# Attention kernel: the order of TensorE's matmuls in the first half of each step, with the first pass and the second pass alternating

**Profile.** One profiled execution on the slowest core, in us unless ns is written; L12 is line 12 of the kernel. 1 busy time (PEld: TensorE's weight loads), 2 busy tenths in 40 slices (PEclk: granted clock), 3 DMA queues, 4 the chain that ended last, 5 costly groups with the idle time before them and its releaser, 6 DMA issues. The chain is left out here.

```text
span 2878.9 us, 65522 instructions
## 1 busy us (share of the span) xinstructions
PE 2811.3 (98%) x26880; PEld 1283.4 (45%) x26880; DVE 2597.8 (90%) x2708; ACT 2407.9 (84%) x4424; POOL 484.5 (17%) x494
## 2 busy tenths in 40 slices
PE   8989999999999999999999999999999999999987
PEld 5544344444444444444444444444444444445665
DVE  1359999999999999999999999999999999965776
ACT  2218899999999999999999999999999999995443
POOL 3000111111111111111111111111111111013443
PEclk9999999999999999999999999999999999999999
DMA  6666333333333333333333333333333333233441
GB/s 196 205 210 200 109 98 95 99 101 100 102 102 100 100 101 104 103 103 102 98 100 102 92 101 99 101 99 103 102 100 100 103 103 104 85 100 111 123 133 50
DMA packets 210334, 319.40 MB, mean 111 GB/s; under 512 B 32832, under 2 KB 141888, under 8 KB 201568
## 3 DMA queue, kind: packets, MB, share of 16 engines
q1 hardware_dynamic: 210048, 315.39, 36.0%
HBM read 204.68 MB, written 111.15 MB: 110 GB/s over the span
## 5 line engine op out<-in xcount | busy, mean ns | idle before, releaser
L628 DVE TENSOR_REDUCE b_chunk_max<-pair 128x1 f32<-128x1024 f32 x2048 | 2363.4, 1216 | 49.2 <-PE pair L501 40.8
L592 ACT ACTIVATE b_probs<-pair 128x512 f32<-128x512 f32 x4096 | 2217.2, 595 | 162.0 <-PE pair L518 45.3
L529 PE MATMUL pair<-b_probs,b_v 128*32 128x256 f32 x16384 | 1310.4, 391 | 5.0
L518 PE MATMUL pair<-b_q,b_k 54*128 54x512 f32 x4096 | 1258.7, 538 | 4.9 <-issue 4.7
L501 PE MATMUL pair<-b_k,b_q 54*128 54x512 bf16 x4096 | 796.4, 387 | 12.2 <-DVE b_chunk_max L628 11.3
L518 PEld LDWEIGHTS pair<-b_q,b_k 54*128 54x128 f32 x4096 | 666.3, 190 | 31.5 <-issue 14.4
L501 PEld LDWEIGHTS pair<-b_k,b_q 54*128 54x128 bf16 x4096 | 194.7, 92 | 854.2 <-issue 836.4
L529 PEld LDWEIGHTS pair<-b_probs,b_v 128*32 128x32 f32 x16384 | 324.4, 108 | 518.5 <-issue 272.6
L678 POOL TENSOR_TENSOR b_neg_parts<-b_neg_max,b_zeros 128x16 fp32r<-128x16 f32 x64 | 14.2, 222 | 2073.2 <-DVE b_neg_max L617 2073.2
L1050 ACT ACTIVATE b_probs<-pair,c_b_col 128x512 f32<-128x512 f32 x128 | 77.5, 686 | 61.4 <-PE pair L1011 60.2
L245 DVE TENSOR_TENSOR a_v<-pair,a_bv_rows 128x256 f32<-128x256 f32 x64 | 24.0, 418 | 92.2 <-PE pair L203 79.3
(11 more groups left out here) (52 smaller groups left out, 879.7 us busy)
## 6 DMA issues: line engine op xcount, KB each, us to landing
fine_parts<-b_fine SPq DMA_DIRECT2D x64, 512.0 KB, 13.2
b_k<-fine_parts SPq DMA_DIRECT2D x128, 256.0 KB
rows<-a_full SPq DMA_DIRECT2D x16, 1024.0 KB
b_row<-rows SPq DMA_DIRECT2D x64, 256.0 KB, 12.2
coarse_parts<-b_coarse SPq DMA_DIRECT2D x64, 256.0 KB, 8.7
v_rows<-a_v SPq DMA_DIRECT2D x4, 4096.0 KB, 24.2
b_q<-coarse_parts SPq DMA_DIRECT2D x128, 128.0 KB
b_k<-coarse_parts SPq DMA_DIRECT2D x128, 128.0 KB
```

The source lines that it names most:

```text
L518: nc.tensor.matmul(banks[bank_of[head, b]], exact(k2[par][a:a + R2, t * P:(t + 1) * P]), exact(q2[par][a:a + R2, j // 2 * N:(j // 2 + 1) * ...
L529: last = nc.tensor.matmul(banks[out_bank[head]][32 * j:32 * j + VW, half * VH:(half + 1) * VH], v2[head % 2][:, t * VW:(t + 1) * VW], prob ...
L592: nc.scalar.activation(probs[:, t % PR, j * N:(j + 1) * N], banks[bank_of[head, b]], ACT.Exp).then_inc(block_read, 1)
L628: nc.vector.tensor_reduce(chunk_max[head % 2][:, c:c + 1], scores1[c % 2][:, :], AX.X, ALU.max).then_inc(chunk_read, 1)
```

**Old kernel.**

- time before, median of 3 runs: 2878.74 us (2877.51 to 2880.23)
- time of the profiled execution: 2880.74 us
- its span: 2878.9 us
- mean granted clock of TensorE: 0.994
- PE busy: 2811.3 us (98%)
- DVE busy: 2597.8 us (90%)
- ACT busy: 2407.9 us (84%)
- PE, values (L529), 16384 matmuls: 1310.4 us, mean 391 ns
- PE, blocks (L518), 4096 matmuls: 1258.7 us, mean 538 ns
- PE, first pass (L501), 4096 matmuls: 796.4 us, mean 387 ns
- DVE, chunk maxima (L628), 2048: 2363.4 us, mean 1216 ns
- ACT, exponentials (L592), 4096: 2217.2 us, mean 595 ns

**Task.**

```python
Q, K, V = (x @ Wq + bq), (x @ Wk + bk), (x @ Wv + bv)      # split in 16 heads of 16
scores = einsum('bqhd,bkhd->bhqk', Q, K) * Hd ** (-0.5) + slopes[:, None, None] * (k - q)
attn = softmax(scores, axis=-1)
out = einsum('bhqk,bkhd->bqhd', attn, V).reshape(B, S, D)
x = layernorm(x + out @ Wo + bo)
x = layernorm(x + (gelu(x @ U1 @ V1 + b1) @ U2) @ V2 + b2)
```

**Modification.** In the first half of each step the chunk's two matmuls and the half's two blocks are issued in another order: the chunk's matmul on the rows from 64, the first block (rows from 0), the chunk's matmul on the rows from 0, the second block (rows from 64). Before, both of the chunk's matmuls came first. The second half keeps chunk, then blocks. In both halves the chunk's matmul on the rows from 64 now comes before the one on the rows from 0. The number and the operands of all matmuls stay as they were.

```diff
--- before.py
+++ after.py
@@ -491,16 +491,21 @@
 
             @block.tensor
             def _(pe):
-                def pass1_chunk(head, c):
+                def pass1_chunk(head, c, between=None):
 
                     t, keys, par = c // 2, c % 2 * CHUNK, head % 2
                     if c == 0:
                         pe.wait_ge(pass1_in[par], landed(head, LOADS1))
                     pe.wait_ge(chunk_read, head * CH + (c + 1))
-                    for i, a in enumerate((0, 64)):
-                        last = nc.tensor.matmul(scores1[c % 2][:, i * N:(i + 1) * N], q1[par][a:a + R1, t * P:(t + 1) * P],
+                    def part(i):
+                        a = 64 * i
+                        return nc.tensor.matmul(scores1[c % 2][:, i * N:(i + 1) * N], q1[par][a:a + R1, t * P:(t + 1) * P],
                                                 k1[par][a:a + R1, keys + i * N:keys + (i + 1) * N], start=True, stop=True)
-                    last.then_inc(chunk_made, 1)
+
+                    part(1)
+                    if between is not None:
+                        between()
+                    part(0).then_inc(chunk_made, 1)
 
                 def wait_bank(user):
 
@@ -539,9 +544,12 @@
                         elif head > 0:
                             values(head - 1, NT + t - LAG, half)
                         beyond, c = divmod(2 * t + FIRST + half, CH)
-                        if head + 1 + beyond < BH:
-                            pass1_chunk(head + 1 + beyond, c)
-                        block_of(head, t, 2 * half)
+                        if half == 0 and head + 1 + beyond < BH:
+                            pass1_chunk(head + 1 + beyond, c, lambda: block_of(head, t, 2 * half))
+                        else:
+                            if head + 1 + beyond < BH:
+                                pass1_chunk(head + 1 + beyond, c)
+                            block_of(head, t, 2 * half)
                         block_of(head, t, 2 * half + 1)
 
                 def chunk_pair(b, tile=None, group=None):
```

**Predicted.** TensorE was taken to pace the kernel at 2.30 us a step; 0.08 us of exposed load less 0.06 us of bank wait, times 1,024 steps, gave about 20 us slower: 2897 us predicted, range 2845 to 2965.

**Effect.** Slower: a run takes 1.2% more time than it did.

The changed kernel takes 2914.4 us (median of four runs, 2912.69 to 2918.19) against 2878.95 us before: a ratio of 1.012, 95% interval 1.0108 to 1.0133, or 35.5 us slower.

A forecast was written before the change was run, and what follows sets the result against it.

The forecast's parts named there:

- The net: Sum per step in the steady part: 0.08 us lost less 0.06 us gained, 0.02 us a step, about 20 us slower.
- The exposed load: First block's weight load, no longer hidden behind a first-pass matmul on its rows: 0.08 us, within 0.10 to 0.18 less overlap.
- The bank's wait: First half: second block's load waits for ScalarE to free its bank; should vanish, gaining at most 0.06 us a step.
- The subtraction 0.08 - 0.06: Per step: 0.08 us for the first block's unhidden load less 0.06 us for the second block's vanished wait, 0.02 us slower.
- VectorE's pace and the later chunk: VectorE needs 2.26 us a step, below the step; the first half's chunk, up to 0.3 us later, is covered by buffer slack.
- The strongest way to the other side: Load overlaps completely, bank's wait goes, VectorE's 2.26 us a step and small work per head set the pace: 2845 us.
- The chance of 0.38 for a faster kernel: Whole kernel: chance 0.38 of being faster, beside 0.12 within 0.2% and 0.50 slower.

**Why the prediction was right, and where its terms were off.**

The main cause: in the changed first half a block opens its group of rows, and its float32 weight load (0.183 us) runs with nothing ahead of it to hide it, where before a first-pass matmul with a bfloat16 load (0.092 us) opened the rows and hid the block's load behind its own stream. A first-pass matmul then has to follow the block on the same rows, and the second block ends only after that, 0.034 us behind it (0.776 against 0.742 us into the half). TensorE's own time for such a half rises from 1.12 to 1.23 us. With only that load cut to 32 columns (0.102 us; 96 of the block's 128 keys are left out), the changed kernel took 2876.7 us instead of 2914.4, and the same cut in the kernel before changed nothing (2879.8 us against 2880.9 beside it).

How the load was hidden before is seen at one moment of that kernel's timeline, 1401.06 us. The block's load (PEld L518) starts with the first-pass matmuls (L501), one of which is on the same rows:

```profile
1400.92 0.39 PE L501 MATMUL pair<-b_k,b_q 54*128 54x512 bf16 x2
1400.92 0.20 PEld L518 LDWEIGHTS pair<-b_q,b_k 54*128 54x128 f32 x1
1400.96 0.57 PE L518 MATMUL pair<-b_q,b_k 54*128 54x512 f32 x1
```

The other part of the edit, the chunk's matmul on the rows from 64 ahead of the one on the rows from 0, stands alone in the second half, which stayed at 1.12 us.

Point by point:

- **The direction and the size.** 2897 us had been predicted, likeliest slower, range 2845 to 2965. It was 2914.4 us. (The prediction's own sum gives 2899; 2897 is 2 us off it.) The net had been put at 0.02 us a step; the steps that make up most of a head measured 0.050 us (2.300 to 2.350).
- **The exposed load** had been taken at 0.08 us, within 0.10 to 0.18 us less some overlap. It was the mis-sized term: the first half became 0.110 us longer than the half that its bank didn't lengthen (1.118 to 1.228), and the second half 0.111 us when it was given the mixed order too (3029.4 us in all). About 0.08 us of that goes with the load's length, as the cut shows (1.228 to 1.149 us with the exponentials shortened too, so that the bank wasn't in the way). Of the other 0.03 us, 0.010 is the rest of the difference between the loads (0.102 to 0.092 us). So what exposure costs is mostly the difference of two loads, since the rows had to be opened by some load before, too. The remaining 0.02 us can be placed, but its cause was not isolated: the block that opens the rows is made (its semaphore is set) 0.326 us after the end of its load, where the first-pass matmul took 0.316 us, and a first-pass matmul is made 0.233 us behind a block, where a block was made 0.220 us behind a first-pass matmul. A small cost of the two kinds of streams side by side would fit and isn't excluded.
- **The bank's wait** had been said to vanish, for a gain of 0.06 us a step. Its size was about right: with exponentials of 384 instead of 512 columns (a quarter of the probabilities is left out) the steps of the kernel before that VectorE didn't hold fell from 2.300 to 2.244 us. The whole kernel fell to 2833.9 us, but of the 0.72 us a head that this is, 0.33 lie in two steps at a head's start. But the mechanism was wrong. The bank came free as late as ever (0.142 us into the first half against 0.138), and the second block's load still waited for it. The wait was covered by the longer chain (weight load, first block, first-pass matmul) in front of the second block: the half is as long as the longer of the two, 1.185 us by the bank and 1.228 us by the chain. With the load cut alone, 1.185 us showed. With the exponentials cut alone, 1.228 us stayed (2908.6 us). With both cut, it was 1.149 us (2834.9 us). The subtraction 0.08 - 0.06 works only where the chain is the longer of the two: then 0.110 less the 0.064 us that the wait had cost (1.182 to 1.118) is the measured 0.046 us. So the wrong mechanism didn't show in the number.
- **The start of a head** wasn't in the sum. There the order before had lost 0.15 and 0.14 us in two steps, and the new one loses less, so that a head gained back 0.23 us, 14 us in all. Without that, 0.050 us a step in 1,024 steps would be 51 us. With 384-column exponentials these steps of the changed kernel are as long as all others (2.356 and 2.344 us), so they hang on ScalarE. That the forecast came within 18 us is in part luck: the load was put 0.03 us a step too low, some 30 us, and the start of a head, left out, gave 14 us back.
- **VectorE's pace and the later chunk** were judged rightly. The chunk is made 0.33 us later in the first half, but the buffer that it goes into had been read 0.35 us before the half began (0.62 before the change), and evening the chunks out by mixing both halves made the kernel slower, not faster.
- **The strongest way to the other side**, 2845 us if the load overlapped completely and the wait went, was out of reach by what the runs show, and here the covered wait matters: with most of the load's cost cut away the first half stopped at 1.185 us, which the bank sets, and the kernel at 2876.7 us. A time below that also needed the banks to be free sooner. With both the load and the exponentials cut the kernel took 2834.9 us. The chance of 0.38 for a faster kernel leaned on a gain that wasn't there.

The Trainium skill's "TensorE: Matmul & The Clock Gate", in "The mechanism", says that TensorE can pull a weight load ahead of matmuls in flight when it goes to other rows or to the background weight buffer. The trace agrees in one place: the second block's load starts at 1403.45 us, ahead of the load at 1403.60 us of the first-pass matmul that precedes it in the program. The same section's list says that a load overlaps with running matmuls only when its row group differs. The trace before contradicts that: the first block's load began 0.003 us after the first-pass matmul on the same rows (0.39 us in flight), and the block was made 0.22 us after the chunk (0.628 against 0.408 us), where a block whose load nothing hides takes 0.51 us from its start.

**What to carry to other kernels.**

Count the weight load that opens a group of rows as exposed (here 0.077 us came off when it was 0.081 us shorter), and let the matmul with the shortest load open the rows; a longer load behind it on the same rows was hidden here. When matmuls on two groups of rows alternate, one may still end only after the one before it in the program (here 0.034 us after it, however early its own load had come), so an order that is balanced on paper (one of each kind on each group) can lengthen the chain. A wait that a reordering seems to remove may only be covered: compare when the resource came free, before and after, and take the longer of the two chains rather than the difference of two terms.

**What the runs showed of the hardware.**

- A weight load of 128 columns took 0.183 us in float32 and 0.092 us in bfloat16; a float32 load of 32 columns took 0.102 us. On trn2 the Trainium skill's "TensorE: Matmul & The Clock Gate", in "LDWEIGHTS (loading the stationary operand)", gives the columns divided by 1.2 as the nanoseconds of a load; an estimate by it is 107 ns for 128 columns. Neither measured load of 128 columns is that, and they differ twofold by type.
- Starts in the timeline don't tell the order of completion: the second block's matmul is shown 0.155 us ahead of the first-pass matmul in front of it (0.185 against 0.340 us into the half), but its semaphore came 0.034 us after that one's (0.776 against 0.742). With the shorter exponentials it is shown starting at 0.078 us, and its semaphore still came at 0.776.
- VectorE could be brought to 36.38 us a head (kernel before with short exponentials), or 1.137 us per chunk with the small work of a head in it; the kernel with both the load and the exponentials cut stopped there too. In both VectorE was busy for over 998 us of 1000 (from 1000 to 2000 us), with reductions 1.13 us apart though each is shown as 1.21 us long, so the shown lengths overlap.
